# State-space layers of a language-model tower: residual in PSUM, normalization by quarters, factor products by halves

**Trace summary.** How to read it: one execution, slowest core, us unless ns; L and a number is a source line. 1 busy time by engine, 2 the same in 40 slices (tenths; PEclk the granted TensorE clock), 3 DMA queues, 4 the chain that set the end, 5 groups by cost and what they waited for, 6 DMA issues and landing times. The chain is left out here.

```text
span 1132.8 us, 11917 instructions
## 1 busy us (share of the span) xinstructions
PE 727.2 (64%) x4615; PEld 379.3 (33%) x4615; DVE 840.9 (74%) x1110; ACT 614.7 (54%) x542; POOL 1.5 (0%) x8
## 2 busy tenths in 40 slices
PE   5521436675668547574993895468384847368998
PEld 2400112232333223233332332347363645232333
DVE  6789799899799899965546536767868686855443
ACT  5768599999999999961511121223122322132443
POOL 0000000000000000000000000000000000000000
PEclk9565668688779868886996698776676868688999
DMA  7886611422323223332003007646383900100000
GB/s 284 291 329 240 227 46 56 133 92 96 110 93 112 78 90 112 103 110 65 3 0 148 1 1 235 211 170 185 149 241 148 291 7 1 20 1 0 10 10 19
DMA packets 74265, 127.95 MB, mean 113 GB/s; under 512 B 24352, under 2 KB 58912, under 8 KB 70632
## 3 DMA queue, kind: packets, MB, share of 16 engines
q1 hardware_dynamic: 74216, 127.29, 33.6%
HBM read 92.26 MB, written 35.01 MB: 112 GB/s over the span
## 5 line engine op out<-in xcount | busy, mean ns | idle before, releaser
L857 PE MATMUL ps<-big 128*32 128x128 f32 (+7 forms) x1200 | 255.6, 491 | 30.7 <-DVE big L1826 19.7
L857 PEld LDWEIGHTS ps<-big 128*32 128x32 f32 (+6 forms) x1200 | 109.2, 176 | 165.0 <-issue 100.7
L1585 DVE TENSOR_TENSOR big<-big 128x4096 f32<-128x4096 f32 x32 | 140.2, 4419 | 16.7 <-ACT big L660 10.6
L653 ACT ACTIVATE big<-work,lnw,prm 128x1024 f32<-128x1024 f32 x128 | 146.7, 1229 | 0.4
L857 PE MATMUL ps<-big,amp 128*64 128x512 f32 x512 | 125.0, 645 | 0.0
L660 ACT ACTIVATE big<-big,cst 128x8192 f32<-128x8192 f32 x16 | 114.0, 7124 | 2.0 <-DVE big L1575 1.9
L857 PE MATMUL ps<-work 128*64 128x512 f32 (+2 forms) x192 | 72.4, 702 | 48.9 <-DVE work L1379 29.0
L857 PE MATMUL ps<-pos,cf 128*32 128x128 f32 x512 | 27.2, 345 | 116.2 <-ACT pos L669 115.9
L1572 DVE TENSOR_SCALAR big<-work,prm 128x1024 int32<-128x1024 f32 x128 | 94.0, 807 | 0.6
L830 ACT ACTIVATE big<-ps,big 128x512 f32<-128x512 f32 x64 | 43.8, 687 | 67.5 <-PE ps L857 67.3
L2006 DVE TENSOR_TENSOR big<-big,ps 128x512 f32<-128x512 f32 x64 | 44.0, 688 | 47.4 <-ACT big L830 47.1
(11 more groups left out here) (336 smaller groups left out, 1071.8 us busy)
## 6 DMA issues: line engine op xcount, KB each, us to landing
mode_tables_t<-big SPq DMA_DIRECT2D x16, 1024.0 KB, 5.5
pos<-mode_tables_t SPq DMA_DIRECT2D x32, 512.0 KB, 3.5
mode_tables<-pos SPq DMA_DIRECT2D x32, 512.0 KB, 2.6
big<-mode_tables_t SPq DMA_DIRECT2D x4, 4096.0 KB, 12.7
big<-mode_tables SPq DMA_DIRECT2D x4, 4096.0 KB, 12.3
big<-taps SPq DMA_DIRECT2D x4, 4096.0 KB, 26.3
pos<-rates_and_turns SPq DMA_DIRECT2D x16, 512.0 KB, 7.9
big<-rates_and_turns SPq DMA_DIRECT2D x4, 2048.0 KB, 13.5
```

Source lines behind the costliest of these rows:

```text
L653: ins = A(eb[p][:, j, sc], xq[:, j], ACT.Exp, scale=prm[:, b, st + j, 9 + sc:10 + sc], bias=lsw[:, sc:sc + 1])
L857: return pe.matmul(out, lhsT, rhs, start=start, stop=stop)
L1585: TT(w, w, q, ALU.mult).then_inc(par["mul_done"][p], 1)
```

**Starting point.**

| what | before |
|---|---|
| median of 3 runs | 1135.45 us (1132.79 to 1137.09) |
| profiled execution, its own time | 1134.64 us |
| span of the profile | 1132.8 us |
| busy, whole span | PE 727.2, PEld 379.3, DVE 840.9, ACT 614.7 us |
| the four layers, 709.77 to 969.00 | 63.91, 65.12, 65.10, 65.10 us |
| VectorE busy in them | 47.36, 48.24, 48.33, 46.21 us |
| TensorE busy in them | 38.84, 42.46, 42.24, 40.54 us |
| ScalarE busy in them | 17.91, 18.46, 18.57, 14.52 us |
| granted TensorE clock in them | 0.74, 0.74, 0.74, 0.76 |

**Computes.**

```python
def s4_block(u, log_dt, Alog, Aim, Cre, Cim, D, Wout, bout):
    dt = jnp.exp(log_dt)[:, None]
    A = -jnp.exp(Alog) + 1j * Aim
    C = Cre + 1j * Cim
    dtA = A * dt
    Cd = C * (jnp.exp(dtA) - 1.0) / A
    vand = jnp.exp(dtA[:, :, None] * jnp.arange(Lq))
    K = 2.0 * jnp.real(jnp.einsum('hn,hnl->hl', Cd, vand))
    y = jnp.fft.irfft(jnp.fft.rfft(u, n=n) * jnp.fft.rfft(K, n=n), n=n)[..., :Lq]
    y = y + D[:, None] * u
    y = jax.nn.gelu(y)
    z = jnp.einsum('oh,bhl->bol', Wout, y) + bout[None, :, None]
    z1, z2 = jnp.split(z, 2, axis=1)
    return z1 * jax.nn.sigmoid(z2)
h = jnp.swapaxes(_layernorm(x), -1, -2)
for i in range(4):
    z = swapaxes(layer_norm(swapaxes(h), ln_scale[i], ln_bias[i]))
    h = s4_block(z, ...) + h
```

**Patch.** The residual stays centred in PSUM banks 4 to 7 through all layers: the turn into the layers writes it there, and each layer's product with `centring` accumulates onto it. Squares and the scaled residual are read from these banks; the fourth block is scaled after the variance operation. All other work of a layer uses banks 0 to 3: the Toeplitz products wait for the last mode copy, `z` uses two banks per block in turn and waits for an earlier gate from block 2 on, the turn back of block 0 stands ahead of `z(3)`. The multiplication by the deviation and the addition of the shift run on quarters of the features, and the first mode products wait for their quarter only. The factor products run on halves of the heads, with one signal per block of 16 heads; inverse products, gelu and first turn follow in the order 0, 2, 1, 3. Two of the four copies after the first turn are ScalarE's.

```diff
@@ -204,6 +204,11 @@
...
+
+        def turned_tiles(t, u):
+
+            jp, c2 = u // 2, u % 2
+            return t[:, 16 * jp:16 * jp + 16].rearrange("p (jj g c) d -> p g jj c d", jj=2, c=2)[:, :, :, c2, :]
@@ -313,9 +318,10 @@
...
-        CEN_LATE = 12 + (NL - 1) * 4
+        CEN_LATE = 12
         SQ_LATE = 12 + (NL - 1) * 4
         TWO_PI = 6.2831845
+        Y_ORDER = (0, 2, 1, 3)
         W_IN = 11 * 16
@@ -767,8 +773,9 @@
...
             def squares(l, u):
-                act.wait_ge(s["cen_ready"], 12 + l * 4 + u + 1)
-                A(squares4[:, 8 * u:8 * u + 8], unit(us, u), ACT.Square).then_inc(s["sq_out"], 1)
+                act.wait_ge(s["gt_ps"], l * 4 + u + 1)
+                A(squares4[:, 8 * u:8 * u + 8].rearrange("p t d -> p (t d)"), ps[:, 4 + u, :], ACT.Square)\
+                    .then_inc(s["sq_out"], 1)
@@ -791,17 +798,22 @@
...
                     imaginary(k)
-                for k in range(4):
-                    act.wait_ge(s["y_ps"], l * 4 + k + 1)
-                    A(yg[:, 4 * k:4 * k + 4, :], ps[:, 4 + k, :].rearrange("p (g t) -> p g t", g=4),
+                for n, k in enumerate(Y_ORDER):
+                    act.wait_ge(s["y_ps"], l * 4 + n + 1)
+                    A(yg[:, 4 * k:4 * k + 4, :], ps[:, k, :].rearrange("p (g t) -> p g t", g=4),
                       ACT.Gelu_apprx_tanh).then_inc(s["yg_ready"], 1)
+                for n in (1, 3):
+                    k = Y_ORDER[n]
+                    act.wait_ge(s["t1_ps"], l * 4 + n + 1)
+                    A(yy[:, :, 16 * k:16 * k + 16].rearrange("p c h -> p h c"),
+                      ps[:, k, :].rearrange("p (h c) -> p h c", h=16), ACT.Copy).then_inc(s["yy_out_a"], 1)
                 for k in (0, 2):
                     act.wait_ge(s["t2_ps"], l * 4 + k + 1)
-                    A(yt[:, 512 * k:512 * k + 512], ps[:, 4 + k, :], ACT.Copy).then_inc(s["yt_out_a"], 1)
+                    A(yt[:, 512 * k:512 * k + 512], ps[:, k, :], ACT.Copy).then_inc(s["yt_out_a"], 1)
...
                     act.wait_ge(s["z_ps"], l * 4 + u + 1)
-                    A(sg[:, u], ps[:, 4 + u, :], ACT.Sigmoid, bias=bcur[:, 1:2]).then_inc(s["sig_done"], 1)
+                    A(sg[:, u], ps[:, 2 * (u % 2) + 1, :], ACT.Sigmoid, bias=bcur[:, 1:2]).then_inc(s["sig_done"], 1)
@@ -1129,12 +1141,16 @@
...
             mm(ps[:, 0, 0:32], turn, lnw[:, 5]).then_inc(s["turn_ps"], 1)
-            for k in range(4):
-                ins = mm(ps[:, 4 + k, :], turn, uu[:, 8 * k:8 * k + 8, :].rearrange("p t d -> p (t d)"))
+            for u in range(4):
+                for g in range(4):
+                    ins = pe.matmul(ps[:, 4 + u, P * g:P * g + P], turn, turned_tiles(uu, u)[:, g], start=g == 0,
+                                    stop=g == 3, skip_group_check=True)
                 ins.then_inc(s["turn_ps"], 1)
...
                 def to_modes(k):
+                    pe.wait_ge(s["uu_ready"], l * 4 + k + 1)
                     for g in range(4 * k, 4 * k + 4):
@@ -1150,56 +1166,56 @@
...
-                pe.wait_ge(s["uu_ready"], l + 1)
                 pe.wait_ge(s["vt_in"], l * 16 + 16)
...
                 modes_turned(1)
+                if past(l):
+                    pe.wait_ge(s["mean_out"], l)
                 to_modes(3)
...
-                if past(l):
-                    pe.wait_ge(s["mean_out"], l)
+                pe.wait_ge(s["xa_out"], l * 4 + 4)
+                pe.wait_ge(s["re_out"], l * 4 + 4)
                 pe.wait_ge(s["t0_in"], l * 16 + 16)
...
-                        pe.matmul(ps[32 * q:32 * q + 32, 4 + g // 4, P * (g % 4):P * (g % 4) + P], uu[:, :, 4 * g + q],
+                        pe.matmul(ps[32 * q:32 * q + 32, g // 4, P * (g % 4):P * (g % 4) + P], uu[:, :, 4 * g + q],
                                   back(t0[:, 4 * g + q, :]), start=g % 4 == 0, stop=False, skip_group_check=True)
...
-                def from_modes(k):
-                    if k % 2 == 0:
-                        pe.wait_ge(s["st_ready"], l * 2 + k // 2 + 1)
+                def from_modes(n, k):
+                    pe.wait_ge(s["st_ready"], l * 4 + n + 1)
                     for g in range(4 * k, 4 * k + 4):
                         for q in range(4):
-                            ins = pe.matmul(ps[32 * q:32 * q + 32, 4 + k, P * (g % 4):P * (g % 4) + P],
+                            ins = pe.matmul(ps[32 * q:32 * q + 32, k, P * (g % 4):P * (g % 4) + P],
                                             sbt[:, 4 * g + q, :], back(pt[:, 4 * g + q, :]), start=False,
...
-                def gelu_turned(k):
-                    pe.wait_ge(s["yg_ready"], l * 4 + k + 1)
+                def gelu_turned(n, k):
+                    pe.wait_ge(s["yg_ready"], l * 4 + n + 1)
                     for g in range(4):
...
-                from_modes(0)
-                from_modes(1)
-                gelu_turned(0)
-                from_modes(2)
-                gelu_turned(1)
-                from_modes(3)
-                gelu_turned(2)
-                gelu_turned(3)
-                pe.wait_ge(s["yy_out"], l * 4 + 4)
+                from_modes(0, Y_ORDER[0])
+                from_modes(1, Y_ORDER[1])
+                from_modes(2, Y_ORDER[2])
+                gelu_turned(0, Y_ORDER[0])
+                from_modes(3, Y_ORDER[3])
+                for n in range(1, 4):
+                    gelu_turned(n, Y_ORDER[n])
+                pe.wait_ge(s["yy_out"], l * 2 + 2)
+                pe.wait_ge(s["yy_out_a"], l * 2 + 2)
                 for k in range(4):
...
                         c = 2 * (4 * k + g)
-                        ins = pe.transpose(ps[:, 4 + k, P * g:P * g + P], yy[:, c:c + 2, :].rearrange("p c h -> p (c h)"),
+                        ins = pe.transpose(ps[:, k, P * g:P * g + P], yy[:, c:c + 2, :].rearrange("p c h -> p (c h)"),
                                            ident)
@@ -1209,30 +1225,40 @@
...
                             k = 2 * jp + jj
-                            ins = mm(ps[64 * jj:64 * jj + 64, 4 * half + u, :], w4l[c2][:, 64 * half:64 * half + 64],
+                            ins = mm(ps[64 * jj:64 * jj + 64, 2 * (u % 2) + half, :], w4l[c2][:, 64 * half:64 * half + 64],
                                      yt[:, 512 * k:512 * k + 512])
...
                     for g in range(4):
-                        ins = mm(ps[:, u, P * g:P * g + P], gl[:, u, P * g:P * g + P], centring)
+                        ins = pe.matmul(ps[:, 4 + u, P * g:P * g + P], gl[:, u, P * g:P * g + P], centring,
+                                        start=False, stop=True, skip_group_check=True)
                     ins.then_inc(s["gt_ps"], 1)
...
                         for g in range(4):
-                            ins = mm(ps[:, 4, 8 * u + 2 * g:8 * u + 2 * g + 2], gl[:, u, P * g:P * g + P], meaning)
+                            ins = mm(ps[:, 3, 8 * u + 2 * g:8 * u + 2 * g + 2], gl[:, u, P * g:P * g + P], meaning)
                     ins.then_inc(s["mean_ps"], 1)
-                for jp in range(2):
-                    pe.wait_ge(s["yt_out_a"], l * 2 + jp + 1)
-                    pe.wait_ge(s["yt_out_d"], l * 2 + jp + 1)
-                    pe.nop().then_inc(s["wait_taken"], 1)
-                    z(2 * jp)
-                    z(2 * jp + 1)
-                for u in range(4):
+                pe.wait_ge(s["yt_out_a"], l * 2 + 1)
+                pe.wait_ge(s["yt_out_d"], l * 2 + 1)
+                pe.nop().then_inc(s["wait_taken"], 1)
+                z(0)
+                pe.wait_ge(s["yt_out_a"], l * 2 + 2)
+                pe.wait_ge(s["yt_out_d"], l * 2 + 2)
+                pe.nop().then_inc(s["wait_taken"], 1)
+                z(1)
+                pe.wait_ge(s["gl_ready"], l * 4 + 1)
+                pe.nop().then_inc(s["wait_taken"], 1)
+                z(2)
+                turned_back(0)
+                pe.wait_ge(s["gl_ready"], l * 4 + 2)
+                pe.nop().then_inc(s["wait_taken"], 1)
+                z(3)
+                for u in range(1, 4):
                     turned_back(u)
@@ -1793,12 +1819,7 @@
...
-            od(TC(lnw[:, 1].rearrange("p (jp c x) -> p jp x c", jp=2, c=2),
-                  ps[:, 0, 0:32].rearrange("p (jp x c) -> p jp x c", jp=2, c=2)))
-            for k in range(4):
-                v.wait_ge(s["turn_ps"], k + 2)
-                od(TC(us[:, 8 * k:8 * k + 8, :].rearrange("p t d -> p (t d)"), ps[:, 4 + k, :]))
-
+            od(TC(lnw[:, 1], ps[:, 0, 0:32]))
             od(v.memset(sums, 0.0))
@@ -1807,23 +1828,39 @@
...
                 od(TS(w, w, -1.0 / D, None, ALU.add))
+            def residual(u):
+                return ps[:, 4 + u, :].rearrange("p (g jj o) -> p g jj o", g=4, jj=2)
+
+            def scaled(u, l):
+                gamma = lsb[:, bass.ds(l, 1), 0:1, :].broadcast_to([P, 4, 2, D])
+                return TT(turned_tiles(uu, u), residual(u), gamma, ALU.mult)
+
+            v.wait_ge(s["turn_ps"], 5)
             for u in range(4):
```

(95 more changed lines are left out.)

**Predicted.** VectorE was taken to bound the four layers, with TensorE and ScalarE in short exchanges. Savings 3 x 3.2 + 4 x 2.8 + 4 x 2.0 + 4 = 32.8 us, less some 2, gave 1104 us, range 1094 to 1117.

**Outcome.** Run time went down by 2.5%.

| what | before | after |
|---|---|---|
| median | 1134.49 us (4 runs, 1132.79 to 1137.09) | 1106.5 us (4 runs, 1104.34 to 1107.16) |
| ratio | | 0.9748, 95% interval 0.9724 to 0.9772 |
| span of the profile | 1132.8 us | 1102.5 us |

The profiled execution after is the shortest of its four (1104.34 us), so the two traces lie somewhat further apart than the medians.

What follows compares the result with a forecast made beforehand.

Steps and rivals of the forecast that it cites:

- Gate and residual: First output product to next variance: 18.0 us become 14.8 by replay, 3.2 us saved, three times.
- The waiting of the last gate behind the first square sum: Within the output-product-to-variance stretch: the last gate now waits behind the first square sum; no separate size given.
- The eight VectorE operations: First output product to variance: eight sums of 0.69 us dropped for four scalings.
- Normalization and modes: Variance to recurrence: 17.5 us become about 14.7 by quarters, 2.8 us saved, four times.
- The hold: Variance to first mode product: quarters would allow 2.9 us, but TensorE's mean products hold it to near 4.8.
- Recurrence: Recurrence of the four layers: no term in the sum, change forecast as 0.
- Factor products: Factor products to second turn, by halves with two copies moved to ScalarE: 2.0 us saved, four times.
- The way to the other side: Toeplitz products wait, TensorE at low clock falls behind VectorE: 4 us a layer lost, 1142 us; slower had chance 0.03.
- Entry and end: Entering and leaving the layers: four VectorE operations of 0.69 us fewer each, about 2 us saved each, an estimate.
- The 2 us that were taken off for handovers: Whole kernel: some 2 us taken off the summed saving for handovers and the new order's waits.

**Why the prediction was right.**

**The outcome.** The forecast was 1104 us with a range of 1094 to 1117; 1106.5 was measured, ratio 0.9748. The main cause, shown on the chip, is the normalization by quarters: with it alone made whole again the kernel took 1121.15 us, 14.7 us more, over half of the 28.0 us gained. In the traces 12.1 us of that came back in its own stage. The second is the residual in PSUM: with it alone back in SBUF the kernel took 1115.48 us, 9.0 us more. The third is the factor products by halves: 1111.77 us with them whole, 5.3 us more, of which the trace has 3.3 in the layers. That the three add up to 29.0 is in part chance. By the traces they are 13.8, 8.8 and 3.3 us, 25.9 of the 29.0 that the layers became shorter, and with normalization and factor products both whole the kernel took 16.9 us more and not the sum of 20.0. The rest belongs to parts of the change that had no run of their own.

**The bound was read rightly.** The prediction said that in a layer the path hangs on VectorE, with TensorE and ScalarE in short exchanges. Between the traces VectorE's busy time fell by 14.9 us and the span by 30.3: both removed work and shorter waits counted, in the stages that the prediction had named.

**Gate and residual: right in size, one part of it credited wrongly.** From the first output product to the next variance, 18.0 us were to become 14.8, three times; they became 15.0 to 15.3, and 9.3 of the 9.6 us came. The waiting of the last gate behind the first square sum was foreseen and is in the trace (a wait of 2.70 us). The eight VectorE operations that the prediction dropped for four scalings were four sums and four scalings; the four sums went, and the saving in operations is the same. Turning block 0 back before the fourth output product is no part of the saving: turned back after it, the stretch was 14.24 to 14.58 us. The turn delays the fourth product and its sigmoid, behind which ScalarE's first square stands. With the residual alone back in SBUF, 5.8 of the 9.3 us came back here; no run prices the other 3.5. Some of them moved over the border of the stage: the scaling of the fourth block (0.69 us at 761.87) now stands behind the variance, where the next stage pays for it.

**Normalization and modes: mechanism right, saving too small.** 11.2 us were forecast from variance to recurrence, 16.8 came. The quarters alone are 12.1 of them: that came back with the normalization alone made whole. The other 4.7 are three things, read from the trace of that kernel against that of the kernel before the change. From the start of the last two mode copies to the recurrence four layers took 9.3 us before and 5.5 after, 3.8 less. These copies took 1.62 to 2.57 us before and 1.34 after, and ScalarE's last one up to 1.87 before and 0.54 after; the Toeplitz products, which ran beside them before, now wait for them. The lines before, second layer:

```profile
789.13 3.95 PE L1170 MATMUL ps<-big 128*32 128x128 f32 x122
789.24 1.87 ACT L786 ACTIVATE big<-ps 64x448 f32<-64x448 f32 x1 [0.33 <-PE ps L1150]
...
791.21 1.47 DVE L1857 TENSOR_TENSOR big<-big 128x256 f32<-128x256 f32 x1
```

From the first mode product to these copies it was 2.3 us less, with a granted clock of 0.70 to 0.81 in place of 0.67 to 0.71. And the first mode product came 1.5 us later in all, behind the scaling that moved. The prediction had none of the three, and no run moved the Toeplitz products alone.

One step of the prediction did not come true, and that was luck in part. The mean products on TensorE were to hold the first mode product until 4.8 us behind the variance. It came at 2.8 to 2.9 in the three layers that have them ahead of it, since they had ended before the first quarter was ready: in the second layer they ran from 759.48 to 763.7 at a granted clock of 0.83, where in the kernel before 40 products of the turn and the means took 8.43 us at 0.52. The hold itself is real. In the kernel with the factor products whole they took 5.87 us at 0.60, the first mode product came at 3.56, and the recurrence began 0.6 us later behind the variance than in the changed kernel.

**Recurrence: a cost that the sum did not have.** It was taken as unchanged and lost 5.3 us over four layers, since the Toeplitz products, pushed behind the last copy by the use of four banks, now run wholly under its first step. Without them it took 10.70 us in every layer against 13.2, 13.5, 13.7 and 12.5. That was in the trace before too: there the first step's operations took up to 2.02 us where later ones took 0.42, while the Toeplitz products ran. The prediction did not speak of VectorE being slowed by them, neither where the overlap was to end nor where it was to begin. The two omissions nearly cancel, 3.8 us gained at the copies and 5.3 lost in the recurrence, and that is luck: one stage gained 5.6 us more than forecast, the next lost 5.3 that were not, and so the total was close.

**Factor products: the term that was too large.** 2.0 us a layer were forecast; 2.1, 0.6, 2.1 and -0.1 came. The order and the early start were as replayed (first inverse product 3.7 us behind, 3.3 forecast; the last half ready at 9.6, 9.1 forecast). The granted clock was not: where it stays low, 32 inverse products take 1.93 us in place of 1.08, and the second turn waits for them.

**The way to the other side.** The prediction's strongest way to a slower kernel was that four banks make the Toeplitz products wait, and that TensorE, idle and then at a low clock, falls behind VectorE by 4 us a layer. The products did wait, but TensorE did not fall behind through it: before the inverse products it stood idle for 12.2 to 13.2 us, less than the 13.4 to 16.5 before the change, and the first 64 inverse products took as long in both (3.6 us in three layers of four before, in all four after). What the wait cost was VectorE's slower first step, 1.3 us a layer. The low clock cost 1.4 and 2.0 us in two layers, behind the pause of 1.1 us between the halves, which the prediction did not speak of. Its 1142 us also do not follow from its own term: 4 us a layer lost beyond all gains are 16 us, which gives 1151.

**Entry and end.** 2 us each were forecast; the entry gave 2.4. The end gave 1.0: there 32 mean products stand on the path and take 3.63 us whatever VectorE saves. The 2 us that were taken off for handovers had no row behind them; by the stages the sum was 3.9 us too large.

**What to carry to other kernels.**

A pass over the whole tile that stands between two engines is worth cutting along the dimension that the consumer walks, when the producer then sets the pace: the consumer's first part disappears under the producer's second. Here that was worth 12.1 us over four layers. When work is pushed off one stretch, replay the stretch it lands on with the rows in which the two had overlapped before; its price is not the length of the work but the slowing of what runs beside it. And judge a small reordering by its own stage in the trace: one that costs 0.7 us a layer was invisible in the total of 1106 us. The work ahead of the layers, which no edit touched, differed by up to 3.8 us from one trace to another.

**What the runs showed of the hardware.**

**TensorE's reads and VectorE's.** VectorE's operations on SBUF were slower while the Toeplitz products ran (0.82, 1.96 and 1.25 us for operations that take 0.42), and with those products left out they took 0.43, 0.42 and 0.42 in the same place. A DMA load does not do this: without the products they kept 0.42 while 396 GB/s came in. The Trainium skill, page "SBUF — State Buffer", section "Who interferes with whom", has the pair of ports shared by VectorE and GpSimd as the only source of contention. GpSimd is busy for 0.00 us in these stretches, so the measurement differs from the page here; whether the two engines meet in SBUF or elsewhere no run shows. Two more places of the kernel after narrow it down, timeline of the first layer, both with TensorE at its high clock:

```profile
713.82 0.61 DVE L1878 COPY big<-ps 64x448 f32<-64x448 f32 x1
...
714.55 1.24 PE L869 MATMUL ps<-big 128*32 128x128 f32 x32
...
714.65 1.10 DVE L1878 COPY big<-ps 64x448 f32<-64x448 f32 x1 [0.23 <-PE ps L1166]
...
739.47 0.62 DVE L1910 TENSOR_TENSOR pos<-big 64x448 f32<-64x448 f32 x1
739.50 1.08 PE L1195 MATMUL ps<-big,pos 128*32 128x128 f32 x32 [1.10 <-DVE pos L1911]
```

The same copy takes 0.61 us with no mode product beside it and 1.10 with them, whereas VectorE's 0.62 us beside inverse products is what it takes elsewhere without them (790.52 in the second layer). Toeplitz and mode products have in common that their stationary operand is read from `uu` at a stride of 64 elements; the inverse products' is dense. Whether the stride is the cause has no run of its own and stays open; the two cases also differ in that the copy reads PSUM and the other operation SBUF. TensorE's rate may count as well: beside the same mode products at a granted clock of 0.50 VectorE's operation at 765.35 took 0.69 us, what it takes without them.

**The granted clock decides what an early start is worth.** The two stretches of inverse products in the first and in the second layer after, by windows (us, busy times, PEclk is the granted clock, 1.00 being 2.4 GHz and 0.50 being 1.2):

```profile
734.75:738.39 3.64, 3.64 (x64) 3.19 (x64) 3.56 (x7) 0.60 (x1) 0.00 (x0) 0.50 0.00 0
739.50:742.17 2.67, 2.67 (x69) 2.11 (x70) 2.56 (x6) 0.60 (x1) 0.00 (x0) 1.00 0.02 6
791.92:795.56 3.64, 3.64 (x64) 3.19 (x64) 3.56 (x7) 0.60 (x1) 0.00 (x0) 0.50 0.00 0
796.66:800.76 4.10, 4.10 (x69) 3.07 (x70) 2.85 (x6) 0.60 (x1) 0.00 (x0) 0.61 0.02 4
```

Both layers run the same first 64 products at the low level after 12.7 and 13.0 us of idle time, then wait 1.1 us for the second half. In one the clock had risen after that, in the other it hadn't (0.50 for the next 32 products), and 69 instructions took 4.10 us in place of 2.67. The Trainium skill, page "TensorE: Matmul & The Clock Gate", section "What's actually happening", says that the default state is throttled and activity releases the throttle; the trace agrees, with 0.50 after the idle time in both. In the kernel before, without the pause of 1.1 us, the products behind the first 64 were at the high level in all four layers (32 in 1.08 us), and the factor stage took 15.65 to 15.87 us. With the Toeplitz products left out it was 13.75 or 13.76 in all four, and with the turn of block 0 put back, 15.2 to 15.9 in all four. So up to 2 us a layer hang on this here. Each kernel has one trace, so whether the edit or the single execution decides it is not shown.
